# Node tables A and B in groups of four blocks, with the first gathers ahead of the last stores of B

## The diff under test

- Tables: groups of four blocks (13 groups, the last of two), each node group laid out with four consecutive rows to a partition, both in the loads of x and in the stores. x and Wm1 are split in a high and a low part, and each product is three passes; the bias goes into A by a fourth product with two rows. ScalarE copies A out of PSUM and writes the high part of B, VectorE writes the low parts. The products of B follow those of A at a distance of seven groups.
- GpSimd, once all of A is stored, issues the 16 gathers of the first four tiles in the table block. That block no longer waits for the stores of B to land; SyncE in layer 0 waits for the first two of them ahead of the first windows and for the rest after tile 3.
- The weights of later stages are loaded in layer 0 by SyncE. The tables for layer 1 (the functions `segment_ends` and `segment_ranks` of before, and `pen`) are made inside the node block: SyncE issues their ten loads (`edge_loads`) at step 4 and their four stores (`edge_stores`) at step 30, VectorE computes in steps 12 to 32, TensorE turns seven pieces in steps 24 and 30.

```diff
+Q = 4
+NG = -(-NB // Q)
+RB = 4
+NEAR = 2 * U
...
+            def size(g):
+
+                return min(Q, NB - g * Q)
+
+            def chunk(t, g):
+
+                return t[Q * P * g:Q * P * g + size(g) * P, :].rearrange("(p c) f -> p c f", c=size(g))
+
+            def place(part, g):
+
+                if part == 0:
+                    return g + max(0, g - LAG)
+                return 2 * g + LAG + 1 if g + LAG < NG else NG + g
+
+            product_at = {place(part, g): (part, g) for part in range(2) for g in range(NG)}
...
+                pool.wait_ge(s_ia, U)
+                for r in range(RA):
+                    pool.wait_ge(s_ast[r], uses(NG, RA, r))
+                pool.sem_inc(s_turn, 1)
+                for s in range(U):
+                    for j in range(G):
+                        pool.indirect_dma_start(ga[:, s, j, :], None, a_t, bass.IndirectOffsetOnAxis(
+                            ap=ia[:, s, j:j + 1], axis=0)).then_inc(s_g[s], 16)
...
+                def store_b(g):
+                    sp.wait_ge(s_bl, g + 1)
+                    sp.dma_start(chunk(bb_t, g), bb_s[:, g % RB, 0:size(g), :, :].rearrange("p c a f -> p c (a f)").bitcast(F32)).then_inc(s_bst[g % RB], 16)
...
+                for g in range(NG):
+                    nxt = g + RX
+                    if nxt < NG:
+                        sp.wait_ge(s_xt_ps, g + 1)
+                        sp.dma_start(xb[:, nxt % RX, 0:size(nxt), :], chunk(d["x"], nxt)).then_inc(s_x[nxt % RX], 16)
+                    sp.wait_ge(s_a, g + 1)
+                    sp.dma_start(chunk(a_t, g), a_s[:, g % RA, 0:size(g), :]).then_inc(s_ast[g % RA], 16)
+                    if g >= LAG:
+                        store_b(g - LAG)
+                for g in range(NG - LAG, NG):
+                    store_b(g)
+                    if g == NG - LAG:
+                        sp.wait_ge(s_rel, 2)
+                        sp.dma_start(rel_t.rearrange("(p c) -> p c", c=2 * T), rel[:, :]).then_inc(s_mask_st, 16)
+                sp.wait_ge(s_mask_st, 16)
...
+                def product(part, g):
+
+                    n, r = place(part, g), g % RH
+                    if n >= 3:
+                        part_3, g_3 = product_at[n - 3]
+                        pe.wait_ge((s_a, s_bl)[part_3], g_3 + 1)
+                    for c in range(size(g)):
+                        out, at = ab[n % 3][:, c // 2, H * (c % 2):H * (c % 2) + H], slice(P * c, P * c + P)
+                        end = c % 2 == 1 or c == size(g) - 1
+                        w = slice(H * part, H * part + H)
+                        pe.matmul(out, x_hi[:, r, at], wm1_hi[:, w], start=(c % 2 == 0), stop=False)
+                        pe.matmul(out, x_hi[:, r, at], wm1_lo[:, w], start=False, stop=False)
+                        last = pe.matmul(out, x_lo[:, r, at], wm1_hi[:, w], start=False, stop=(end and part == 1))
+                        if part == 0:
+                            last = pe.matmul(out, ones[:, :], bm1_hl[:, :], start=False, stop=end)
+                    last.then_inc((s_a_ps, s_b_ps)[part], 1)
...
+                pe.wait_ge(s_bias_row, 4)
+                for g in range(NG):
+                    pe.wait_ge(s_xl, g + 1)
+                    product(0, g)
+                    if g >= LAG:
+                        product(1, g - LAG)
+                    if g + 2 < NG:
+                        turn(g + 2)
+                for g in range(NG - LAG, NG):
+                    product(1, g)
 
             @block.scalar
...
+                for g in range(NG - LAG, NG):
+                    product(1, g)
...
+                def b_high(g):
+                    n, k = place(1, g), size(g) // 2
+                    at_least(act, s_bst[g % RB], 16 * (g // RB))
+                    act.wait_ge(s_b_ps, g + 1)
+                    act.copy(bb_s[:, g % RB, 0:size(g), 0, :].rearrange("p (b c) f -> p b c f", c=2),
+                             ab[n % 3][:, 0:k, :].rearrange("p b (c f) -> p b c f", f=H)).then_inc(s_bh, 1)
+                def a_out(g):
+                    n, k = place(0, g), size(g) // 2
+                    at_least(act, s_ast[g % RA], 16 * (g // RA))
+                    act.wait_ge(s_a_ps, g + 1)
+                    act.copy(a_s[:, g % RA, 0:size(g), :].rearrange("p (b c) f -> p b c f", c=2),
+                             ab[n % 3][:, 0:k, :].rearrange("p b (c f) -> p b c f", f=H)).then_inc(s_a, 1)
...
+                def low(g):
+                    dve.wait_ge(s_xh, g + 1)
+                    dve.tensor_tensor(x_lo[:, g % RH, 0:P * size(g)], bank[g % 2][:, 0:P * size(g)],
+                                      x_hi[:, g % RH, 0:P * size(g)].bitcast(F32), ALU.subtract).then_inc(s_xl, 1)
+
+                def b_low(g):
+                    n, k = place(1, g), size(g) // 2
+                    dve.wait_ge(s_bh, g + 1)
+                    dve.tensor_tensor(bb_s[:, g % RB, 0:size(g), 1, :].rearrange("p (b c) f -> p b c f", c=2),
+                                      ab[n % 3][:, 0:k, :].rearrange("p b (c f) -> p b c f", f=H),
+                                      bb_s[:, g % RB, 0:size(g), 0, :].rearrange("p (b c) f -> p b c f", c=2).bitcast(F32),
+                                      ALU.subtract).then_inc(s_bl, 1)
...
-                            pool.wait_ge(s_idx, t + 1)
+                            pool.wait_ge(s_idx, t - U + 1)
...
+                def short():
+                    for r in range(NEAR // U):
+                        sp.wait_ge(s_bst[r], 16)
+                    for s in range(U):
+                        sp.dma_start(rel[:, s, :], rel_t[T * s:T * s + T].partition_broadcast(P)).then_inc(s_mask[s], 16)
+                        window(sp.value_load(tile_first[0:1, s:s + 1], min_val=0, max_val=N - 1), s)
+                    sp.dma_start(first_i[:, :], d["tile_first"][0, :].partition_broadcast(P)).then_inc(s_tabled, 16)
...
+                    body(0)
+                    all_of_b()
+                    with sp.Fori(1, IT - 1) as i:
+                        body(i)
+                    body(IT - 1)
...
-                            if isinstance(t, int) and t == 0:
-                                segment_ends()
-                            if isinstance(t, int) and t == 1:
-                                segment_ranks()
...
+                    if k == 4:
+                        edge_loads()
+                    if k == 30:
+                        edge_stores()
...
+                    if k == 24 or k == 30:
+                        g0 = 0 if k == 24 else 4
+                        pe.wait_ge(s_ended, 1)
+                        at_least(pe, s_ranked, g0 // 4)
+                        for g in range(g0, min(g0 + 4, RN)):
+                            c0 = RG * (g - g0)
+                            last = pe.transpose(bank[7][:, c0:c0 + RG], ended[:, g, :], ident[0:RG, 0:RG])
+                        last.then_inc(s_turned, 1)
...
+                    if k == 12:
+                        dve.wait_ge(s_edges, 10 * 16)
+                        dve.tensor_tensor(same[:, :], cur_i[:, :], prev_i[:, :], ALU.is_equal).then_inc(s_conv, 1)
+                    if k == 13:
+                        dve.wait_ge(s_conv, 1)
+                        dve.tensor_scalar(pen[:, :], same[:, :], -RESTART, RESTART, ALU.mult, ALU.add).then_inc(s_tables, 1)
+                    if k == 14:
+                        dve.tensor_copy(w_hi[:, :], w_f[:, :]).then_inc(s_conv, 1)
+                    if k == 15:
...
+                    if k == 26 or k == 32:
+                        g0, g1 = (0, 4) if k == 26 else (4, RN)
+                        here = slice(RG * g0, RG * g1)
+                        dve.wait_ge(s_conv, 7)
+                        dve.wait_ge(s_turned, 1 + g0 // 4)
```

More of the change, by code:

```diff
@@ L157, in program @@
         idx = sb("idx", [P, 2], I32)
+        degree = sb("degree", [P, NB])
+        cb = ExitStack()
+        bb_s = cb.enter_context(nc.sbuf_tensor("bb_s", [P, RB, Q, 2, H], F32R))
         s_turn, s_aggr = sem("pool_turn"), sem("dve_aggr")
+        s_w = sem("weights")
+        s_bst = [sem(f"n0_bst{r}") for r in range(RB)]
+        s_g = [sem(f"l0_gather{s}") for s in range(U)]
         psum = ctx.enter_context(nc.psum_tensor("psum", [P, 8, 512], F32))
@@ L187, in program @@
[L187 to L190, removed]
-            block = sx.enter_context(nc.Block())
-            def past(i, s, ahead):
-                return isinstance(i, int) and i * 2 * C + s + ahead >= NB
+            far = tmp("far", [1, 1])
+            wm1_hi, wm1_lo = tmp("wm1_hi", [P, 2 * H], F32R), tmp("wm1_lo", [P, 2 * H], F32R)
@@ new lines, in program @@
+            xb = tmp("xb", [P, RX, Q, D])
+            x_hi, x_lo = tmp("x_hi", [P, RH, Q * P], F32R), tmp("x_lo", [P, RH, Q * P], F32R)
+            a_s = tmp("a_s", [P, RA, Q, H])
+            bm1_f, bm1_hi, bm1_lo = tmp("bm1_f", [2, H]), tmp("bm1_hi", [2, H], F32R), tmp("bm1_lo", [2, H], F32R)
```

(170 more changed lines are left out.)

332 lines of the change are left out of this document (130 added, 202 removed).

## The program it belongs to

```python
msg_in = concat([x[src], x[dst]], -1)          # 100000 x 256
h = relu(msg_in @ Wm1 + bm1)                   # 256
h = relu(h @ Wm2 + bm2)                        # 256
agg = segment_mean(h @ Wm3 + bm3, dst)
x = layernorm(2 * x + relu(concat([x, agg]) @ Wn1 + bn1) @ Wn2 + bn2)
...                                            # layer 1: segment_max over
                                               # x[dst] @ Wd + x[src] @ Ws + w * ww, node update, layernorm
```

## Baseline

| | us |
|---|---|
| time, median of 3 | 2277.49 |
| the profiled execution: its own time / its span | 2277.55 / 2275.7 |
| last store of B issued | 81.15 |
| layer 0 block begins | 88.23 |
| first second-layer product of tile 0 | 103.87 |
| the last idle of TensorE in tile 1 ends | 121.71 |
| last gather of layer 0 issued | 1101.55 |
| busy PE / DVE / ACT / POOL | 2073.9 / 1541.4 / 1076.8 / 1537.1 |

### One profiled run, no edit

The page is one execution under the profiler, slowest core; times in us unless marked ns, Lnnn a source line. Parts: engine busy times, 40 slices in busy tenths (PEclk is TensorE's granted clock), DMA queues, the critical chain, the costliest instruction groups (busy, mean ns, idle before and its releaser), DMA issues. The chain is left out here.

```text
span 2275.7 us, 51659 instructions
## 1 busy us (share of the span) xinstructions
PE 2073.9 (91%) x13420; PEld 1905.7 (84%) x13420; DVE 1541.4 (68%) x3315; ACT 1076.8 (47%) x2754; POOL 1537.1 (68%) x1604
## 2 busy tenths in 40 slices
PE   7599999999999999999899689878888987987987
PEld 5499999999999999999899578767777876876776
DVE  5589989898989989898766445445454444455444
ACT  4378787888778787888676111111111111111111
POOL 4367777777777777777200577777777777777774
PEclk8799999999999999999999555565566556556555
DMA  9845555555555555555322333323333333333331
GB/s 297 284 131 154 153 153 153 154 152 155 153 153 155 154 154 153 154 153 155 89 76 78 77 81 82 84 83 82 81 84 82 83 84 82 81 84 82 83 84 48
DMA packets 204429, 276.52 MB, mean 122 GB/s; under 512 B 42717, under 2 KB 158335, under 8 KB 204373
## 3 DMA queue, kind: packets, MB, share of 16 engines
q0 software_dynamic: 64160, 158.63, 25.2%
q1 hardware_dynamic: 140212, 117.23, 18.0%
HBM read 247.73 MB, written 27.96 MB: 121 GB/s over the span
## 5 line engine op out<-in xcount | busy, mean ns | idle before, releaser
L1285 POOL DMA_INDIRECT gp<-p_t,ia x784 | 747.0, 953 | 402.1 <-issue 211.3
L485 POOL DMA_INDIRECT ga<-a_t,ia x784 | 762.4, 972 | 251.5 <-issue 241.9
L1480 ACT COPY rowed<-psum 128x512 f32<-128x512 f32 x196 | 114.9, 586 | 860.9 <-PE psum L1392 860.9
L657 PE MATMUL psum<-wm_hi,h_hi 128*128 128x256 f32 x1568 | 456.1, 291 | 1.7 <-DVE end_at L943 1.2
L658 PE MATMUL psum<-wm_lo,h_hi 128*128 128x256 f32 x1568 | 438.3, 279 | 0.0
L659 PE MATMUL psum<-wm_hi,h_lo 128*128 128x256 f32 x1568 | 438.2, 279 | 0.0
L1529 DVE TENSOR_TENSOR_SCAN sc<-pen,sc,psum 128x512 f32<-128x512 bf16 x196 | 250.8, 1279 | 216.0 <-PE psum L1383 212.0
L1401 PEld LDWEIGHTS psum<-pick,rowed 128*128 128x128 f32 x1568 | 334.3, 313 | 0.9 <-DVE pick L1537 0.7
L1401 PE MATMUL psum<-pick,rowed 128*128 128x64 f32 x1568 | 332.7, 388 | 0.3 <-issue 0.3
L1383 PE MATMUL psum<-diag,gp 128*128 128x128 f32 x784 | 201.4, 406 | 133.6 <-DMA gp<-p_t,ia 133.3
L1383 PEld LDWEIGHTS psum<-diag,gp 128*128 128x128 f32 x784 | 129.0, 202 | 218.5 <-DMA gp<-p_t,ia 201.6
(11 more groups left out here) (181 smaller groups left out, 3191.9 us busy)
## 6 DMA issues: line engine op xcount, KB each, us to landing
rel<-rel_t SPq DMA_DIRECT2D x196, 128.0 KB
win<-bb_t SPq DMA_DIRECT2D x392, 64.0 KB
pen<-pen_t SPq DMA_DIRECT2D x196, 128.0 KB, 3.0
bb_t<-bb_s SPq DMA_DIRECT2D x10, 1280.0 KB, 6.8
ga<-a_t,ia POOLq DMA_INDIRECT x784
gp<-p_t,ia POOLq DMA_INDIRECT x784
a_t<-a_s SPq DMA_DIRECT2D x10, 640.0 KB, 5.2
xb<-in_x SPq DMA_DIRECT2D x10, 320.0 KB, 7.1
```

Of the source, the lines that this page charges most:

```text
L485: pool.indirect_dma_start(ga[:, s, j, :], None, a_t, bass.IndirectOffsetOnAxis(ap=ia[:, s, j:j + 1], axis=0)).then_inc(s_g[s], 16)
L657: pe.matmul(out, h1_hi[:, q, k, here], wm2_hi[:, k, :], start=(jj == 0 and k == 0), stop=False)
L1285: pool.indirect_dma_start(gp[:, s, j, :], None, p_t, bass.IndirectOffsetOnAxis(ap=ia[:, s, j:j + 1], axis=0)).then_inc(s_g[s], 16)
```

## Expected

It took DMA to bound the table block and GpSimd's gathers layer 0; 2277.5 us, minus 29 for an earlier 21st gather, plus 5 given back in the node block, gave 2253 us, 8 times in 10 between 2242 and 2267.

## Measured

Run time went up by 1.7%.

The changed kernel takes 2313.98 us (median of 4 runs, 2311.40 to 2318.18) against 2276.77 us before (median of 4 in the same session): ratio 1.0166, 95% interval 1.0154 to 1.0178. It is slower by 1.7%.

The account below looks back on a forecast made before the run.

Parts of the forecast that it names:

- The step that failed: Table block: TensorE's 350 narrow products and 50 transposes, at 0.12 us an instruction, take about 50 us and stay hidden.
- The rival that came true: Table block: TensorE at half clock, 400 instructions some 96 us, steady stretch from 112, kernel 2283 us; chance of slower 0.05.
- the main sum: Whole kernel: 2277.5 us, less 29 for the earlier 21st gather, plus 5 given back in the node block, gives 2253.
- Start of layer 0: End of table block: no wait for B to land, so block ends near 70 us, layer 0 starts near 74, against 88.23.
- From there to the 17th gather: Layer 0's beginning: 13 us with the early gathers already there, putting the 17th gather at 87 us.
- From the 17th to the 21st gather: Layer 0: 17th gather at 87 us, 21st at 92, with no table making between tiles 0 and 1.
- Given back in the node block: Layer 1's tables there: 8 us of VectorE work, seven transposes, 3.5 MB of DMA on SyncE's queue cost 5 us.
- GpSimd's gathers pace layer 0: Layer 0: 764 gathers fill 980.30 us; only how early the steady stretch begins counts, its length stays.
- the 340 to 360 GB/s: Table block: estimated DMA rate for longer rows, moving some 26.4 MB in 73 to 78 us.

## Looking back

### Why the prediction was wrong

The prediction was 2253 us, faster; measured are 2313.98 us, slower by 37 us. The main cause is the two-row bias product of table A, put between full products: with it left out the kernel takes 2275.88 us, 38 us less, and with the same product padded to 128 rows 2285.17 us, 29 us less.

- **The step that failed.** TensorE's 350 products and 50 transposes in the table block were priced at 0.12 us each, about 50 us, hidden behind DMA. In fact TensorE was busy from 12 to 96 us and set the pace, 6.5 us for a group of A, where the price of 0.12 us gave 2.4. Two things make up the difference. The two-row products open gaps: the three full products and the bias product of one block take 1.45 us at the low clock where four full ones would take 0.85. And the low clock itself, 1.2 GHz, lasted until 65.5 us; it rose in the first run of twelve full products. The next group of A, with the same eight switches at 2.4 GHz, took 3.8 us (65.91 to 69.72). So of the 4.1 us that a group takes too long, some 2.7 go with the clock and 1.4 with the gaps. Grouping the two-row products, without making them fewer, brought a group of A to 2.7 us and the time to 2280.70 us. So each switch between two rows and 128 costs TensorE time, and with eight such switches in a group it stayed at the low clock. The Trainium skill, TensorEngine Tiling (Array Packing), Key Properties, says that changing the tiling mode drains TensorE, and in When to Use Tiling it pairs a contraction of 32 with 4x row tiling. If the two-row product runs in such a mode, which no trace here names, every bias product costs two drains; the traces agree in the times, with 0.53 us against 0.24 at the full clock. The average of a steady stretch of equal shapes prices no product of another shape.
- **The rival that came true.** The slower case named in the prediction was this one in kind: half clock through the tables (measured until 65.5 us). The slower outcome had a chance of 0.05, and the rival put the 21st gather at 112 us; it came at 148.45 us, as the gaps were not in it. Its sum also let 96 us of TensorE work begin at 0, where the first product came at 11.89 us, and left only 16 us from the end of that work to the 21st gather, where the main sum had 22 from the end of the block.
- **Start of layer 0.** Expected at 74 us, with the block ending near 70; measured at 122.71. With the bias product over 128 rows SyncE had issued its last store of B by 72.2 us, near the 70, but layer 0 began at 85.7 us: GpSimd issues its 16 early gathers one in 1.25 us after the last store of A has landed (59.24 to 79.07), and layer 0 began 6.6 us behind the last of them. I had let the block end with the stores of B and had no term for the gathers. With the gathers moved into layer 0 as well, it began 1.2 us after SyncE's last issue (81.8 and 83.0), and the time was 2275.09 us.
- **From there to the 17th gather.** Expected 13 us, measured 18.3 (122.71 to 141.05), as VectorE waited 6.9 us for the first nodes of the tiles, loaded behind four windows. Loaded ahead of them, it was 12.1 us, and the kernel took 2309.19 us, 5 us less. The 16 gathers that were already there saved 3.3 us of this stretch (21.6 us in the kernel before); GpSimd then stood idle for 24.34 us. From the 17th to the 21st gather 5 us were expected and 7.4 measured.
- **Given back in the node block.** Expected 5 us, measured 9.4. It was not the work between but a queue: ten loads issued by SyncE at step 4 ahead of a block of x, for which TensorE waited 7.0 us. Spread over ten steps behind the loads of x, the kernel took 2305.81 us, 8 us less, TensorE's wait fell to 1.4 us, and GpSimd's wait for layer 1 was again as long as before (163.4 and 163.3 us), with the work of VectorE and TensorE still in the block. The work between cost next to nothing; the 3.5 MB on SyncE's queue stood in the prediction, but not as a wait of the loads of x behind them.
- **What was right.** GpSimd's gathers pace layer 0, and only the start of that stretch counts: 980.7 us from the 21st to the last gather before, 981.7 after. Most of the table block is bound by DMA once TensorE is repaired (385 to 418 GB/s between 40 and 70 us with 128 rows), though the 340 to 360 GB/s taken for the whole block were not reached: up to 85.7 us the mean was 315. From the start of layer 0 to the 21st gather it was 6.9 us less than before. Of these, 3.3 lie ahead of the 17th gather; that the other 3.6 come from the table making removed between tiles 0 and 1 fits, but was not tested alone.

The rest of the change without the bias product is worth nothing here: with that product left out the ratio to the kernel before is 0.9995 (0.9985 to 1.0005). What layer 0 gains, the node block gives back: in that trace the 21st gather comes at 111.56 us against 120.82, and the first of layer 1 at 1265.93 against 1265.84. No run has the repaired bias together with the spread loads and the first nodes loaded early, so what the change could give with all three stays open.

### What to carry to other kernels

Price a product by its own shape and by its neighbours: here a product of two rows between products of 128 added about four times what its columns cost, and TensorE stayed at the low clock for 53 us beside it; pad it to 128 rows, or put such products together. Work started early brings little if the engine then waits for the next condition anyway (3.3 us here), and it can hold a block open (about 12 us here: 13.5 us behind SyncE's last issue with the early gathers, 1.2 without). Loads that are moved into a running pipeline go behind that pipeline's own loads in the queue, a few at a time.

### What the runs showed of the hardware

In the changed kernel the granted clock in the records read 1.00 from 12 to 65.5 us while full products of 256 columns followed each other at 0.21 us, the spacing that goes with a granted clock of 0.50 elsewhere (kernel before, 104.2 to 105.5 us). The Trainium skill, TensorE: Matmul & The Clock Gate, Seeing it yourself, warns that the clock events of a trace can be unreliable; the trace agrees. The spacing of equal products is the check here.

In two of the traces, that of the grouped bias products and that of 128 rows with the gathers in layer 0, VectorE's small cast of the bias (2x256) took 12.68 and 12.54 us in place of 0.29 to 0.46 in the other five traces of changed kernels, and ended as GpSimd's memset of the sums did; the products then began at 20 us. Here are the two lines in the kernel with the grouped bias products:

```profile
4.96 12.68 DVE L381 CAST bm_hi<-bm_f 2x256 fp32r<-2x256 f32 x1
6.41 11.08 POOL L245 MEMSET agg_sum<- 128x13158 f32 x1
```

The Trainium skill, SBUF — State Buffer, Who interferes with whom, has a pair of ports that GpSimd uses and that VectorE's casts can use too, the one that issues first blocking the other for a whole instruction; the trace agrees in the ends (17.64 and 17.49 us), though not in the recorded order of the starts. That this is also the spread of the kernels with repaired bias (2276.25 to 2289.97 us with 128 rows, 2276.26 to 2288.97 us grouped) fits: the trace with 128 rows has no late start and is of the fastest execution, that of the grouped products has it and is of the slowest. As each has only one trace, it is not shown.
